# A two-layer conditioned transformer on one core: gates by transfers, new load and engine orders, the second context prepared in the first feed-forward block

## Chip, cores and metric

One Trainium2 chip, the kernel runs on one core. The metric is the device time of one execution in microseconds (us).

## The reference

16 batch entries of 64 tokens, 128 features, 16 heads of 8. Two layers, each of self-attention, cross-attention to one shared context, and a feed-forward of width 512. Layer 0 shifts and scales each norm by projections of `cond` and turns queries and keys by a rotary table. Layer 1 modulates the norms of self-attention and feed-forward by `silu(cond) @ W_mod`, multiplies those two outputs by gates from the same product, and has plain norms in the cross-attention, of the tokens and of the context:

```python
# layer 0
x = x + attn(rope(q(adaln(x))), rope(k(...)), v(...)) @ sa_out_w.T   # self
x = x + attn(rope(q(adaln(x))), rope(k(context)), v(context)) @ ca_out_w.T
x = x + gelu(adaln(x) @ w1.T + b1) @ w2.T + b2
# layer 1
x = x + gate_a * (self_attn(ln(x) * (1 + scale) + shift) @ W_proj + b_proj)
x = x + cross_attn(q = ln(x) @ W_qc, k, v = ln(context) @ W_kvc) @ W_cproj + b_cproj
x = x + gate_m * (gelu_tanh(mod(ln(x)) @ W_mlp1 + b) @ W_mlp2 + b)
```

## The kernel before

Two batch entries make a pair of 128 token rows, so there are 8 pairs. The six blocks (SELF0, CROSS0, FFN0, SELF1, CROSS1, FFN1) of 8 pairs each make 48 items g = 0 to 47. A software pipeline runs over steps t = -2 to 53. In step t each engine executes, in an order written out by hand in its own loop `for t in steps()`, one stage of up to eight different items: statistics of item t+2 (VectorE, L675), normalising of t+1 (L690; for items 2 to 15 ScalarE does it, L504), the transpose of t (`turn_input`, TensorE, L864) and its modulation (`modulate`, ScalarE, L474), the projections of t-1 (`project`), the scores of t-2, the column maxima of t-3 (`column_maxima`, L725, and `join_maxima`, L733), subtraction of the maxima from the scores, exponentials and weighing of the values of t-4 (`take_maxima`, `exponentials`, `weigh_values`), division by the sums, transpose and copy of the output of t-5 (`divide`, `turn_output`, `copy_output`), and the block's output product and residual of t-6. In feed-forward blocks the first product is that of t-2, the second that of t-5. GpSimd spreads the queries over head blocks (`spread_q`, QM), raises the variances to the power -1/2 (rstd) and adds biases. An engine is in order, so a wait at one instruction holds back all that stand behind it; semaphores are counted up once per operation.

The maxima pass through a transfer: VectorE writes `mx`, SyncE sends it to `flat` (L363), and `take_maxima` (L947) of the next step subtracts it in PSUM by a matmul. The exponential of an item reads two of the four banks of the tile `ST_ps`, and the scores of the item two later go to the same two.

The places that the change touches:

- Start. SyncE loads pair 0 of x, weights and then the other seven pairs; ScalarE's queue loads `condT`, `vec`, `const` (with the identity that transposes need), `few`, `sel`, `row` and `bias_rep`. TensorE runs `raise_clock(3)`, three products of 512 columns on ones, then in step -1 the first modulation and `raise_clock(2)`; the transpose of item 0 is in step 0. VectorE normalises item 0 in step -1, and behind it takes the statistics of item 1, which wait for the other pairs of x. GpSimd clears `ctx_VM` in step -1.
- Gates. `modulation_dit` and `rows` (TensorE, step 21 = `DIT_STEP`) make the layer-1 modulation and 16 gate rows with their bias; `set_rows` splits the rows into two parts of a shorter format, and `gates` (steps 22 to 25) spreads them by products with `pairs` over the 64 rows of each entry, from where `spread_gates` (VectorE, L636) copies them to `gate_rep`. These use bank 2 of `ST_ps`.
- Second context. In CROSS1 each item carries its context pair along: statistics, rstd, normalising, transpose and copy are done for x and for ctx (`sources`, second tile of `z` and `xnT`), and `project` makes q, k and v; ScalarE adds the bias of q and k (L517) and places v in `VM` (L533, four copies).
- Order. ScalarE modulates item t before it copies the output of t-5. VectorE takes statistics of t+2 behind normalising and rotary.

## Time and profile before

| what | us |
|---|---|
| median of three runs | 205.76 (205.12 to 206.4) |
| the profiled execution's own time | 204.38 |
| its span, first to last instruction | 202.6 |
| TensorE busy in the span | 185.9 |
| VectorE, ScalarE, GpSimd busy | 153.7, 127.6, 124.2 |

The profiled execution took 1.78 us more than its span, for what lies around it. Busy time of TensorE counts modelled ends, so two products side by side overlap in it. Lines are those of the kernel listed above; L821 is the helper that issues nearly all matmuls, so those are told apart by their tiles. A matmul of 32-bit data is recorded as two passes, hence "x8" for four matmuls.

### The profile page before, as it was taken

To read this page: it belongs to the slowest core of one execution; us is meant where nothing else is said; L and a number is where in the kernel's file an instruction comes from. 1 tells how busy PE (TensorE), PEld (TensorE's weight loads), DVE (VectorE), ACT (ScalarE), POOL (GpSimd) and SP (SyncE) were. 2 spreads that over 40 slices of the span, in tenths; PEclk is the share of its full clock that TensorE was granted. 3 is DMA by queue.
4 is the path that set the end of the run, shared out by engine and by line. 5 is a ranking of instruction groups with operands and counts; after the bars stand their busy time and mean duration, and the time that the engine had idled before them with its cause. 6 is when DMAs were issued, how large, how long until landed. Compare 5 with 4: busy or idle time off the path is not lost.

```text
span 202.6 us, 6026 instructions
## 1 busy us (share of the span) xinstructions
PE 185.9 (92%) x2038; PEld 135.8 (67%) x2038; DVE 153.7 (76%) x494; ACT 127.6 (63%) x373; POOL 124.2 (61%) x197
## 2 busy tenths in 40 slices
PE   7799699999999998989999899999999999886994
PEld 3386467665765765769789476665776767675994
DVE  6477987889998999663565887999999988953533
ACT  2256576666466445388568877777656777469861
POOL 6467375556776775313045987888888866725520
PEclk9999999999999999996999999999999999999999
DMA  5995000000000000000000000000000000000001
GB/s 146 338 400 151 5 5 2 5 5 5 5 2 8 2 5 2 5 5 3 0 0 0 5 2 6 3 6 3 5 2 6 2 8 2 5 2 5 27 27 55
DMA packets 7512, 6.41 MB, mean 32 GB/s; under 512 B 2853, under 2 KB 6185, under 8 KB 7482
## 3 DMA queue, kind: packets, MB, share of 16 engines
q1 hardware_dynamic: 6864, 5.51, 9.0%
q10 hardware_dynamic: 618, 0.52, 0.8%
q8 instruction: 17, 0.28, 0.6%
q14 instruction: 13, 0.11, 0.2%
HBM read 5.23 MB, written 0.52 MB: 28 GB/s over the span
## 4 chain that ended last, share of the span: by engine, by line
PE 58%; DVE 17%; issue 9%; ACT 8%; DMA 5%; SPq 1%; DVEq 0%; ACTq 0%
PE ST_ps L821 17%; PE O_ps L821 14%; PE QK_ps L821 10%; PE ST_ps L955 7%; PE VY_ps L821 5%; DVE mk L731 3%; ACT P L555 3%; DMA x<-in_x 3%; DMA flat<-mx 2%; PE O_ps L983 2%; PE T_ps L873 2%; DVE turned L712 2%; ACT xnT L498 2%; DVE stats L681 2%; DVE o L763 1%
## 5 line engine op out<-in xcount | busy, mean ns | idle before, releaser
L399 POOL TENSOR_TENSOR QM<-qkT,const 128x512 f32<-128x512 f32 x64 | 65.5, 1044 | 34.3 <-DVE qkT L723 13.9
L555 ACT ACTIVATE P<-ST_ps 128x1024 f32<-128x1024 f32 x32 | 32.8, 1025 | 47.4 <-PE ST_ps L955 47.4
L408 POOL TENSOR_TENSOR rstd<-var,minus_half 128x1 f32<-128x1 f32 x56 | 30.9, 558 | 31.5 <-DVE var L687 31.5
L731 DVE TRANSPOSE_TENSOR_REDUCE mk<-ST_ps 128x32 f32<-128x1024 f32 x32 | 40.0, 1250 | 3.0 <-PE ST_ps L821 3.0
L821 PEld LDWEIGHTS O_ps<-VM,P 128*64 128x64 f32 x768 | 24.4, 138 | 19.4 <-issue 19.4
L821 PE MATMUL QK_ps<-xnT,w 128*128 128x128 f32 x224 | 33.7, 286 | 0.7 <-ACT hT L577 0.7
L498 ACT ACTIVATE xnT<-T_ps,mod_shift,mod_scale 128x64 f32<-128x64 f32 x80 | 28.2, 412 | 5.3 <-DVE mod_shift L614 3.8
L821 PEld LDWEIGHTS QK_ps<-xnT,w 128*128 128x128 f32 x224 | 28.9, 196 | 1.8 <-issue 1.0
L821 PE MATMUL O_ps<-VM,P 128*64 128x18 f32 x768 | 26.7, 212 | 1.2 <-ACT oT L565 1.2
L821 PE MATMUL ST_ps<-QM,qkT 64*64 64x512 f32 x192 | 26.3, 615 | 0.7 <-ACT P L555 0.7
L955 PE MATMUL ST_ps<-flat,negsel 128*128 128x512 f32 x64 | 23.5, 448 | 3.3 <-DMA flat<-mx 3.3
L699 DVE TENSOR_SCALAR z<-x,mv,rstd 128x128 f32<-128x128 f32 x34 | 14.6, 428 | 2.5 <-POOL rstd L408 2.2
L873 PE MATMUL T_ps<-const,z 128*128 128x128 f32 x56 | 14.6, 284 | 1.9 <-ACT xnT L498 1.9
L681 DVE BATCH_NORM_STATS2 stats<-x 128x6 f32<-128x128 f32 x48 | 13.7, 285 | 2.1 <-DMA x<-in_x 2.1
L741 DVE TENSOR_TENSOR mx<-mk 32x32 fp32r<-32x32 f32 x64 | 13.1, 205 | 2.0
L533 ACT ACTIVATE VM<-QK_ps 64x64 f32<-64x64 f32 x64 | 14.3, 223 | 0.6
L955 PEld LDWEIGHTS ST_ps<-flat,negsel 128*128 128x128 f32 x64 | 9.5, 188 | 5.2 <-DMA flat<-mx 4.4
L983 PE MATMUL O_ps<-const,o 128*128 128x128 f32 x32 | 10.2, 318 | 2.8 <-DVE o L763 2.5
L821 PE MATMUL VY_ps<-w,oT 128*128 128x128 f32 x64 | 12.7, 280 | 0.0
L780 DVE TENSOR_TENSOR x<-x,VY_ps 128x128 f32<-128x128 f32 x28 | 8.0, 287 | 5.9 <-PE VY_ps L821 5.3
L873 PEld LDWEIGHTS T_ps<-const,z 128*128 128x128 f32 x56 | 7.9, 141 | 6.8 <-DVE z L699 2.7
L821 PEld LDWEIGHTS O_ps<-ctx_VM,P 128*64 128x64 f32 x256 | 8.2, 138 | 6.3 <-issue 6.3
(91 smaller groups left out, 312.0 us busy)
## 6 DMA issues: line engine op xcount, KB each, us to landing
w<-in_w SPq DMA_DIRECT2D x2, 512.0 KB, 9.3
w<-in_w SPq DMA_DIRECT2D x2, 384.0 KB, 5.3
ctxT<-in_ctxT SPq DMA_DIRECT2D x1, 512.0 KB, 7.9
w<-in_w SPq DMA_DIRECT2D x2, 256.0 KB, 8.8
ctx<-in_ctx SPq DMA_DIRECT2D x1, 512.0 KB, 11.5
flat<-mx SPq DMA_DIRECT2D x32, 8.0 KB
out_x<-x SPq DMA_DIRECT2D x8, 64.0 KB, 1.6
x<-in_x SPq DMA_DIRECT2D x1, 448.0 KB, 6.1
```

Source lines behind the costliest of these rows:

```text
L399: nc.gpsimd.tensor_tensor(QM[:, a % 3, b], q, hp_mask, ALU.mult).then_inc(qm_ready, 1)
L408: nc.gpsimd.tensor_tensor(rstd[:, g % 2, i:i + 1], var[:, g % 2, i:i + 1], minus_half[:], ALU.pow).then_inc(rstd_done, 1)
L498: i = nc.scalar.activation(xnT[:, g % 3, 0, b], T_ps[:, S * b:S * b + S], ACT.Identity, scale=mod_scale[:, k, 2 * p + b:2 * p + b + 1], bi ...
L533: i = nc.scalar.activation(VM[at:at + 64, m % 4, b, :, VC * h2:VC * h2 + HD], value_tile(g)[64 * b:64 * b + 64, 64 * h2:64 * h2 + 64].rear ...
L555: nc.scalar.activation(P[:, a % 2].rearrange("p b h s -> p (b h s)"), ST_ps[:, 1024 * (a % 2):1024 * (a % 2) + 1024], ACT.Exp, scale=SCALE ...
L681: nc.vector.bn_stats(stats[:, g % 2, i], src[:, p]).then_inc(stats_done, 1)
L699: nc.vector.tensor_scalar(z[:, g % 2, i], src[:, p], mv[:, g % 2, i, 0:1], rstd[:, g % 2, i:i + 1], ALU.subtract, ALU.mult).then_inc(z_rea ...
L731: nc.vector.tensor_reduce(mk[:, a % 2], ST_ps[:, 1024 * (a % 2):1024 * (a % 2) + 1024].rearrange("p (j q) -> p q j", q=32), AX.X, ALU.max, ...
L821: return nc.tensor.matmul(out, lhsT, rhs, start=first, stop=last)
L873: mm = nc.tensor.transpose(T_ps[:, 128 * i:128 * i + 128], z[:, g % 2, i], ident)
L955: i = nc.tensor.matmul(ST_ps[:, at:at + 512], negsel[:, b], flat[:, a % 2], start=False, stop=True, skip_group_check=True)
L983: nc.tensor.transpose(O_ps[:, 384:512], o[:, a % 2], ident).then_inc(o_turned, 1)
```

## The change

- Context: keys and values of CROSS1 are made for all eight pairs in FFN0, steps 18 to 24 (`CONTEXT_STEP` = 18): VectorE takes the statistics of four pairs each in steps 18 and 19, GpSimd raises all eight variances at once (step 20), VectorE normalises four pairs each in steps 20 and 21, TensorE turns them in steps 21 and 22 into banks 1 and 3 of `ST_ps`, VectorE copies them into `ctxT`; in steps 23 and 24 TensorE makes the keys of four pairs with one product of 512 columns and their values with four of 128; ScalarE adds the key bias and places one half of the values, VectorE the other half, in `ctx_kT` and `ctx_VM`. CROSS1's items then have one norm, one transpose and only q, and read `ctx_kT` and `ctx_VM` as CROSS0's do.
- Gates: the rows (without a bias product; VectorE adds a loaded `gate_bias`) and the modulation are made one step earlier, in step 20, ahead of the scores and the first product. 16 transfers from SyncE, ahead of the maxima transfer of the first SELF1 item, each spread one row over 64 partitions of `gate_rep`. `few`, `row`, `pairs` and the products and copies of gates go.
- Loads: `const` is first in ScalarE's queue, `few` and `row` are gone, `bias_rep` moves to SyncE behind `wmod`; the output weights `o0` move from the first part of the weights to the second.
- Start: `raise_clock` 2 and 1 in place of 3 and 2; the transpose of item 0 is in step -1, ahead of the first modulation; GpSimd clears `ctx_VM` in step 0.
- Order: ScalarE copies the output of t-5 ahead of modulating t; VectorE takes the statistics of t+2 ahead of normalising t+1 and of the rotary.

The diff, cut to its core, first the constants, the transfers, GpSimd and ScalarE:

```diff
-DIT_STEP = 21
+DIT_STEP = 20
+CONTEXT_STEP = 18
...
-W_PARTS = [(0, W_COLS["o0"][1]), (W_COLS["q1"][0], W_COLS["o1"][1]), (W_COLS["w1_2"][0], W_COLS["w2_2"][1]),
+W_PARTS = [(0, W_COLS["v0"][1]), (W_COLS["o0"][0], W_COLS["o1"][1]), (W_COLS["w1_2"][0], W_COLS["w2_2"][1]),
...
+            def spread_gates():
+
+                sp.wait_ge(rows_ready, 1)
+                for q in range(PAIRS):
+                    for b in range(2):
+                        n = 2 * q + b
+                        sp.dma_start(gate_rep[64 * b:64 * b + 64, q].rearrange("p n d -> p (n d)"),
+                                     gate[n:n + 1].unsqueeze(1).broadcast_to([1, S, 2 * D])).then_inc(gate_loaded[q], 16)
+
...
             sp.dma_start(ctx[:], ctx_d.rearrange("(p t) d -> t p d", p=PAIRS)).then_inc(loaded["ctx"], 16)
             for a in range(len(ATTN_ITEMS)):
 
+                if a == 2 * PAIRS:
+                    spread_gates()
                 sp.wait_ge(mx_ready, 2 * a + 2)
...
+                if t == 0:
                     clear_context_values()
+                if t == CONTEXT_STEP + 2:
+                    invert_context_deviations()
...
         def _(act):
+            act.dma_start(const[:], const_d).then_inc(loaded["const"], 16)
             act.dma_start(condT[:], condT_d).then_inc(loaded["vec"], 16)
             act.dma_start(vec[:], vec_d).then_inc(loaded["vec"], 16)
-            act.dma_start(const[:], const_d).then_inc(loaded["const"], 16)
-            act.dma_start(few[:], few_d).then_inc(loaded["few"], 16)
             act.wait_ge(sel_cleared, 1)
             act.dma_start(sel[0:4].rearrange("p b c -> p (b c)"), few_d[0:4, F_SEL:F_SEL + 256]).then_inc(loaded["sel"], 16)
-            act.dma_start(row[:], row_d).then_inc(loaded["row"], 16)
-            act.dma_start(bias_rep[:].rearrange("p n d -> p (n d)"),
-                          row_d[0:1, R_FB2:R_FB2 + 4 * D].broadcast_to([128, 4 * D])).then_inc(loaded["bias"], 16)
+            act.dma_start(gate_bias[:], row_d[0:1, R_GA:R_GA + 2 * D].broadcast_to([B, 2 * D])).then_inc(loaded["gate_bias"], 16)
             act.wait_ge(loaded["vec"], 32)
             nc.scalar.activation(silu_e[:], condT[:], ACT.Exp, scale=-1.0).then_inc(silu_exp, 1)
...
+            def bias_late_keys(n):
+
+                act.wait_ge(late_k_done, n + 1)
+
+                act.wait_ge(s_done, 2 * PAIRS)
+                nc.scalar.activation(ctx_kT[:, 4 * n:4 * n + 4].rearrange("p a b s -> p (a b s)"), late_bank(0),
+                                     ACT.Identity, bias=vec[:, V_K4:V_K4 + 1]).then_inc(late_k_ready, 1)
...
+            def place_late_values(n):
+
+                act.wait_ge(late_v_done, n + 1)
+
+                act.wait_ge(av_done, 2 * PAIRS)
+                for h2 in range(2):
+                    to, values = late_values(h2, 0, n)
+                    i = nc.scalar.activation(to, values, ACT.Identity)
+                i.then_inc(late_v_left, 1)
+
...
                 if attn(t - 4):
                     exponentials(t - 4)
+                if attn(t - 5):
+                    copy_output(t - 5)
                 if valid(t):
                     modulate(t)
-                if attn(t - 5):
-                    copy_output(t - 5)
...
+            def set_gates():
 
...
+                dve.wait_ge(loaded["gate_bias"], 16)
+                nc.vector.tensor_tensor(gate[:], ST_ps[:, 1024:1536][0:16, 256:512], gate_bias[:], ALU.add).then_inc(rows_ready, 1)
 
```

Then VectorE and TensorE:

```diff
+                pairs_of = range(4 * n, 4 * n + 4)
+                for q in pairs_of:
+                    nc.vector.bn_stats(ctx_stats[:, q], ctx[:, q]).then_inc(ctx_stats_done, 1)
+                for q in pairs_of:
+                    dve.wait_ge(ctx_stats_done, q + 1)
+                    nc.vector.bn_aggr(ctx_mv[:, q], ctx_stats[:, q]).then_inc(ctx_mv_done, 1)
+
...
+            def normalise_context(n):
+
+                dve.wait_ge(ctx_rstd_done, 1)
+                for q in range(4 * n, 4 * n + 4):
+                    i = nc.vector.tensor_scalar(ctx[:, q], ctx[:, q], ctx_mv[:, q, 0:1], ctx_rstd[:, q:q + 1],
+                                                ALU.subtract, ALU.mult)
+                i.then_inc(ctx_z_ready, 1)
...
+            def copy_turned_context(n):
+
+                dve.wait_ge(ctx_t_done, n + 1)
+
+                dve.wait_ge(ctx_v_done, 2)
+                nc.vector.tensor_copy(ctxT[:, 4 * n:4 * n + 4].rearrange("p a b s -> p (a b s)"),
+                                      late_bank(n)).then_inc(ctx_turned, 1)
...
+                if valid(t + 2):
+                    statistics(t + 2)
                 if valid(t + 1) and not scaled(t + 1):
                     normalise(t + 1)
                 if attn(t - 1) and kind(t - 1) in ROPE:
                     rope(t - 1)
                     rope_sum(t - 1)
-                if valid(t + 2):
-                    statistics(t + 2)
                 if t in (1, 2):
                     rope_context(t - 1)
+                if t in range(CONTEXT_STEP, CONTEXT_STEP + 2):
+                    context_statistics(t - CONTEXT_STEP)
+                if t == CONTEXT_STEP + 1:
+                    context_variances()
+                if t in range(CONTEXT_STEP + 2, CONTEXT_STEP + 4):
+                    normalise_context(t - CONTEXT_STEP - 2)
+                if t in range(CONTEXT_STEP + 3, CONTEXT_STEP + 5):
+                    copy_turned_context(t - CONTEXT_STEP - 3)
+                if t in range(CONTEXT_STEP + 5, CONTEXT_STEP + 7):
+                    place_late_values(t - CONTEXT_STEP - 5)
+                if t == DIT_STEP:
+                    set_gates()
+                    set_modulation_dit()
 
         @block.tensor
...
+            def rows():
+
                 wait(pe, p_ready, attention_index(FFN0 * PAIRS))
...
-                pe.wait_ge(loaded["row"], 16)
-                for n, (part, r) in enumerate(((2, R_GA), (5, R_GM))):
...
+                for n, part in enumerate((2, 5)):
+                    i = matmul(ST_ps[:, 1024:1536][0:16, 256 + 128 * n:384 + 128 * n], siluT[:], wmod[:, 128 * part:128 * part + 128])
                 i.then_inc(rows_ps_done, 1)
...
                 if k == CROSS0:
                     parts = [("q", xin, 0), ("qs", xin, 128)]
...
+            def turn_context(n):
+
+                pe.wait_ge(ctx_z_ready, n + 1)
+                pe.wait_ge(p_ready, 2 * PAIRS)
+                for j in range(4):
+                    i = nc.tensor.transpose(late_bank(n)[:, 128 * j:128 * j + 128], ctx[:, 4 * n + j], ident)
+                i.then_inc(ctx_t_done, 1)
+
+            def project_late_context(n):
+
+                pe.wait_ge(w_loaded[CROSS1], 16)
+                pe.wait_ge(ctx_turned, 2)
+                wait(pe, late_k_ready, n)
+                matmul(late_bank(0), wt("k4"), ctxT[:, 4 * n:4 * n + 4].rearrange("p a b s -> p (a b s)")).then_inc(late_k_done, 1)
+                wait(pe, late_v_left, n)
+                wait(pe, late_v_right, n)
+                for j in range(4):
+                    i = matmul(late_bank(1)[:, 128 * j:128 * j + 128], ctxT[:, 4 * n + j].rearrange("p b s -> p (b s)"), wt("v4"))
+                i.then_inc(late_v_done, 1)
...
-            raise_clock(3)
+            raise_clock(2)
...
-                if valid(t):
-                    if t == 0:
-                        pe.wait_ge(loaded["const"], 16)
+                if t == -1:
+                    pe.wait_ge(loaded["const"], 16)
+                    turn_input(0)
+                if valid(t) and t > 0:
...
+                if t == DIT_STEP:
+                    rows()
+                    modulation_dit()
...
                     modulation(0, 2)
-                    raise_clock(2)
...
+                if t in range(CONTEXT_STEP + 3, CONTEXT_STEP + 5):
+                    turn_context(t - CONTEXT_STEP - 3)
+                if t in range(CONTEXT_STEP + 5, CONTEXT_STEP + 7):
+                    project_late_context(t - CONTEXT_STEP - 5)
```

VectorE's order at the very start, from its last memset to the first modulation, before:

```order
L784 MEMSET flat 128x1024
L681 BN_STATS stats<-x 128x6
L684 BN_AGGR mv<-stats 128x2
L687 TENSOR_SCALAR var<-mv 128x1
L699 TENSOR_SCALAR z<-x,mv,rstd 128x128
L681 BN_STATS stats<-x 128x6
L684 BN_AGGR mv<-stats 128x2
L687 TENSOR_SCALAR var<-mv 128x1
L612 TENSOR_SCALAR mod_scale<-VY_ps,vec 128x16
```

and after the change:

```order
L877 MEMSET flat 128x1024
L731 BN_STATS stats<-x 128x6
L734 BN_AGGR mv<-stats 128x2
L737 TENSOR_SCALAR var<-mv 128x1
L731 BN_STATS stats<-x 128x6
L734 BN_AGGR mv<-stats 128x2
L737 TENSOR_SCALAR var<-mv 128x1
L791 TENSOR_SCALAR z<-x,mv,rstd 128x128
L672 TENSOR_SCALAR mod_scale<-VY_ps,vec 128x16
```

The normalising of item 0 (z) stood between the statistics of items 0 and 1; now it stands behind both.

TensorE's order from step 20, starting with the transpose of an attention output (O_ps from const and o), to the end of step 22, with the turn and second attention product of the next steps left out at "..."; before:

```order
L983 MATMUL O_ps<-const,o 128x128
L821 MATMUL QK_ps<-xnT,w 128x128 x4
L873 MATMUL T_ps<-const,z 128x128
L821 MATMUL VY_ps<-w,oT 128x128
L821 MATMUL O_ps<-w,hT 128x128 x4
L821 MATMUL ST_ps<-xnT,w 128x128 x4
L821 MATMUL ST_ps<-siluT,wmod 128x16 x4
L821 MATMUL ST_ps<-wmod,siluT 16x128
L821 MATMUL ST_ps<-row,few 16x128
...
L821 MATMUL VY_ps<-w,hT 128x128 x4
L821 MATMUL QK_ps<-xnT,w 128x128 x4
L821 MATMUL ST_ps<-gate,pairs 128x256 x4
```

and after the change:

```order
L1091 MATMUL O_ps<-const,o 128x128
L922 MATMUL ST_ps<-wmod,siluT 16x128 x2
L922 MATMUL ST_ps<-siluT,wmod 128x16 x4
L922 MATMUL QK_ps<-xnT,w 128x128 x4
L956 MATMUL T_ps<-const,z 128x128
L922 MATMUL VY_ps<-w,oT 128x128
L922 MATMUL O_ps<-w,hT 128x128 x4
L922 MATMUL ST_ps<-xnT,w 128x128 x4
L1011 MATMUL ST_ps<-const,ctx 128x128 x4
...
L922 MATMUL ST_ps<-xnT,w 128x128 x4
L922 MATMUL ST_ps<-ctxT,w 128x512
L922 MATMUL ST_ps<-w,ctxT 128x128 x4
```

The modulation (ST_ps from siluT and wmod) went ahead of the first product of step 20, the turned context (ST_ps from const and ctx) stands in its old place and again in step 22, and the gate products gave way to keys (128x512) and values (from w and ctxT) in steps 23 and 24.

## Rows read from the trace of the kernel before

**Rows 1.** The profile page: busy time of each engine; GB/s in 40 slices of the span

```profile
PE 185.9 (92%) x2038; PEld 135.8 (67%) x2038; DVE 153.7 (76%) x494; ACT 127.6 (63%) x373; POOL 124.2 (61%) x197
...
GB/s 146 338 400 151 5 5 2 5 5 5 5 2 8 2 5 2 5 5 3 0 0 0 5 2 6 3 6 3 5 2 6 2 8 2 5 2 5 27 27 55
```

**Rows 2.** Chain of waits (start us, us, what): layer-0 self-attention, then cross-attention, then layer-1 cross-attention

```profile
34.26 0.33 PE O_ps L983
...
38.99 0.33 PE O_ps L983
...
71.53 1.03 ACT P L555
...
75.44 1.03 ACT P L555
...
144.17 0.33 PE O_ps L983
...
152.75 0.33 PE O_ps L983
```

**Rows 3.** Timeline of the start (start us, us, engine, operation; idle before it, releaser)

```profile
1.44 5.05 PE L821 MATMUL ST_ps<-warm 128*128 128x512 f32 x6 [1.44 <-DVE warm L782]
...
4.00 2.03 POOL L434 MEMSET ctx_VM<- 128x2304 f32 x1
4.09 2.01 DVE L699 TENSOR_SCALAR z<-x,mv,rstd 128x128 f32<-128x128 f32 x1 [0.74 <-POOL rstd L408]
...
8.20 0.29 DVE L681 BATCH_NORM_STATS2 stats<-x 128x6 f32<-128x128 f32 x1 [2.09 <-DMA x<-in_x]
...
9.31 0.70 ACT L498 ACTIVATE xnT<-T_ps,mod_shift,mod_scale 128x64 f32<-128x64 f32 x2 [3.82 <-DVE mod_shift L614]
...
10.32 1.13 PE L821 MATMUL QK_ps<-xnT,w 128*128 128x128 f32 x8
```

**Rows 4.** Timeline of one step of layer-0 self-attention, VectorE alone

```profile
35.53 0.69 DVE L712 TENSOR_TENSOR turned<-QK_ps,const 128x512 f32<-128x512 f32 x1 [0.57 <-PE QK_ps L821]
...
36.60 0.28 DVE L681 BATCH_NORM_STATS2 stats<-x 128x6 f32<-128x128 f32 x1
...
37.21 1.25 DVE L731 TRANSPOSE_TENSOR_REDUCE mk<-ST_ps 128x32 f32<-128x1024 f32 x1
```

**Rows 5.** Waits, whole span, then 20:50 us (waited for: us in total, times, longest)

```profile
PE O_ps L821 <- ACT oT L565: 2.3, 4, 0.7
...
PE O_ps L983 <- DVE o L763: 1.3, 5, 0.5
```

**Rows 6.** Timeline around the first feed-forward block's beginning, TensorE

```profile
91.38 2.05 PE L821 MATMUL QK_ps<-xnT,w 128*128 128x128 f32 x8 [0.34 <-ACT hT L577]
...
96.04 0.96 PE L821 MATMUL ST_ps<-siluT,wmod 128*128 128x16 f32 x8
...
98.21 0.33 PE L873 MATMUL T_ps<-const,z 128*128 128x128 f32 x1
```

**Rows 7.** Groups by line and shape (busy us, mean ns; idle before, releaser)

```profile
L821 PE MATMUL ST_ps<-ctxT,w 128*128 128x512 f32 x8 | 3.9, 606 | 0.0
...
L699 DVE TENSOR_SCALAR z<-ctx,mv,rstd 128x128 f32<-128x128 f32 x8 | 3.0, 370 | 0.0
L821 PE MATMUL ST_ps<-gate,pairs 16*128 16x256 f32 x16 | 2.9, 301 | 0.0
L639 DVE COPY gate_rep<-ST_ps 128x512 f32<-128x512 f32 x4 | 2.8, 692 | 3.7 <-PE ST_ps L821 3.7
...
L681 DVE BATCH_NORM_STATS2 stats<-ctx 128x6 f32<-128x128 f32 x8 | 2.2, 270 | 0.0
...
L821 PE MATMUL O_ps<-w,ctxT 128*128 128x128 f32 x16 | 2.1, 275 | 0.0
```

**Rows 8.** Chain of waits: the two maxima transfers that TensorE waited for after 110 us

```profile
114.83 1.98 DMA flat<-mx
...
127.06 2.61 DMA flat<-mx
```

More of the change, by code:

```diff
@@ L135, in valued_index @@
     block, pair = divmod(g, PAIRS)
-    return sum(k in (SELF0, SELF1, CROSS1) for k in KINDS[:block]) * PAIRS + (pair if KINDS[block] in (SELF0, SELF1, CROSS1) else 0)
+    return sum(k in (SELF0, SELF1) for k in KINDS[:block]) * PAIRS + (pair if KINDS[block] in (SELF0, SELF1) else 0)
 ATTN_ITEMS = [g for g in range(N_ITEMS) if KINDS[g // PAIRS] in ATTN]
-VALUED_ITEMS = [g for g in ATTN_ITEMS if KINDS[g // PAIRS] != CROSS0]
+VALUED_ITEMS = [g for g in ATTN_ITEMS if KINDS[g // PAIRS] in (SELF0, SELF1)]
 FFN_ITEMS = [g for g in range(N_ITEMS) if KINDS[g // PAIRS] not in ATTN]
@@ L173, in build @@
         siluT = sb("siluT", [D, B])
-        gate = sb("gate", [B, 2, 2 * D], F32R)
-        pairs = sb("pairs", [B, PAIRS * 2 * S], F32R)
+        gate = sb("gate", [B, 2 * D])
         gate_rep = sb("gate_rep", [128, PAIRS, 2, D])
@@ L234, in build @@
         rows_ready = sem("rows_ready")
[L235 to L237 removed]
+        gate_loaded = [sem(f"gate_loaded_{n}") for n in range(PAIRS)]
         sel_ready = sem("sel_ready")
@@ L405, in invert_deviation @@
                     wait(pool, z_ready, norms_before(g - 1))
-                for i in range(1 + (kind(g) == CROSS1)):
+                for i in range(1):
                     wait(pool, var_done, before + i + 1)
```

146 lines of the change are left out of this document (78 added, 68 removed).

## The prediction

> **What bounds the kernel now.** I read the page first: TensorE is busy 185.9 of the span's 202.6 us and no other engine above 153.7 [rows 1]. So what takes matmuls off it can pay everywhere, and work moved to others pays only where they are waited for. The chain of waits then tells what sets the length of a step; I read it by stage, from one instruction to its twin a step later. In layer 0's self-attention the output transpose comes every 38.99 - 34.26 = 4.73 us, and VectorE alternates with TensorE: rotary, sum, statistics, maxima, division, then TensorE's transpose and projection, then the rotary again. In cross-attention of layer 0 the exponential comes every 75.44 - 71.53 = 3.91 us; between two of them lie scores, weighing and maxima on TensorE, a loop that nothing in this change shortens. In layer 1's cross-attention two steps take 152.75 - 144.17 = 8.58 us, 4.29 each, and the chain passes through VectorE's division [all rows 2]. The start is a straight line: warm-up, load of x, statistics, modulation, first projection at 10.32 [rows 3].
>
> The sum is made against the profiled execution, 204.38 us; the median is 205.76, so I add 1.38 at the end. About 1% is what a measurement of this kernel tells from no change.
>
> **A, the start: +2.0.** Before, the statistics of item 1 wait for the seven pairs of x until 8.20, the modulation follows, item 0 is modulated at 9.31 and TensorE projects at 10.32, 2.12 us behind the load. The z of item 0 was ready long before (4.09 + 2.01 = 6.10) [rows 3]. Now z of item 0 stands behind those statistics, and TensorE's transpose of item 0 and the first modulation behind that z. So behind the load come: statistics 0.6 (36.60 to 37.21 [rows 4]), z 0.3 to 0.4, the transpose 0.3, the modulation products and two small VectorE operations, ScalarE's 0.70; then the transpose of item 1, in front of the projection, needs the z of item 1, and that stands behind one more set of statistics. GpSimd's 2.03 us memset now starts right after rstd of item 1, that is at about 8.2 + 0.7 + 0.6 = 9.5, and ends at 11.5. A z beside this memset took 2.01 us instead of 0.37 (3.0 us for 8 of them, [rows 7]) and ended with it [rows 3]. So item 1's z ends at about 11.6 and the projection starts at 11.9: +1.6.
>
> The Trainium skill ("SBUF — State Buffer", "SBUF: two separate sides") says that GpSimd and some VectorE modes take a shared port by a lock for a whole instruction. The trace's 2.01 us agrees. By that rule the memset is moved from a z with slack to one without; without it the +1.6 would be about +1.2.
>
> Against this the load lands earlier: 88 KB of `few` and 64 KB of weights no longer lie ahead of x; at 338 GB/s in that slice [rows 1] that is 0.45, I take -0.4 (bounds 0 and -1.0, if small pieces cost more than bytes). And TensorE, which ran from 1.44 without a pause, now stops after two warm products until z, at about 9. Its six passes of 512 columns took 5.05 us, 0.84 each [rows 3]; the context's passes of the same width, right behind, 0.49 (3.9 for 8 [rows 7]). Eight passes of 128 columns took 1.13 at 10.32 and 2.05 at 91.38 [rows 3, 6]: two clock levels, 1.2 and 2.4 GHz. If it needs the same 5 us of work again from 9 on, it is slow until 14 and loses half of 11.9 to 14, 1.05. It may also have stayed fast. I take +0.8, bounds 0 and +2.5 (twice as long at the low level). A = 1.6 - 0.4 + 0.8 = +2.0, bounds +0.3 and +4.1.
>
> **B, statistics ahead of the rotary: -1.4.** In the self-attention of layer 0 VectorE waits 0.57 for the projection ahead of the rotary, and then spends 0.6 on statistics between the rotary's sum and the next maxima [rows 4]. These 0.6 now fall into the wait. What is late next is TensorE: in this stage it waits for the division 1.3 us in 5 steps by its own rows [rows 5], 0.26 each, and up to the 0.57. I take 0.35 in each of the four full steps of 4.73, 1.4; bounds 0.5 and 2.2.
>
> **C, the output copied first: -0.9.** In four steps TensorE's weighing waits for ScalarE's copy of the last output, 2.3 us in all [rows 5], because the copy stands behind the modulation. They are the two last exponential steps of either layer's attention. In the later one of each pair ScalarE must then load a table and make a gelu that TensorE waits for (0.34 at 91.38 [rows 6]); the order of its own work doesn't shorten that sum. So two pay, 2.3 / 4 = 0.58 each less what the transfer of the maxima then leaves: -0.9, bounds 0 and -1.2. Elsewhere the copy moves no wait.
>
> **D, first feed-forward block: +1.2.** Removed from TensorE: modulation and rows at their old place, 98.21 - 95.9 = 2.3 [rows 6], and 16 passes for the gates, 2.9 busy [rows 7], 2.7 without overlaps; 5.0. Added: eight transposes at the 0.11 to which neighbouring passes are spaced, 0.9; two products of 512 columns for keys (4 passes of 0.49), 2.0; 16 passes for values as the first context's, 2.1 [rows 7]; 5.0. Modulation and shorter rows, 0.96 [rows 6] + 0.45, now stand in step 20, where TensorE waited 0.34 for gelu: 1.1 not hidden. VectorE gets two lots of statistics of four pairs, 1.45 each by half of 2.2 and the aggregates, which stand ahead of the divisions of items 14 and 15; in front of these it idled about a microsecond each. So the division is 0.5 to 1 late and the transpose behind it too, but it hides partly behind the same gelu. I count 0.1 on top: D = 5.0 - 5.0 + 1.1 + 0.1 = +1.2, bounds -0.6 (the slow level at 91.38, which costs some 1.7 where it falls on 3.4 us of matmuls, may go) and +2.5. VectorE's other additions (8 normalisings 3.0, two copies at 0.69, halves of values, against 2.8 of gate copies [rows 7]) fit in steps in which it is half idle. The 16 gate transfers go out while SyncE has nothing to send before 114.83 [rows 8]: nothing, or the wait at the first SELF1 residual if they were 10 us late.
>
> **E, cross-attention of layer 1: -2.7.** Per item a transpose, k and v (0.11 + 0.22 + 0.22) leave TensorE, four ScalarE copies, one rstd, and on VectorE statistics 0.27 and a z of 0.37 with their aggregates [rows 7]. VectorE was the bound at 4.29; less about 0.5 of spaced work it would be 3.8, TensorE 3.7. Next is the exponential loop at 3.91 [rows 2], or, where gates delay `join_maxima`, the maxima transfer: 1.98 in one wait, 2.61 in the other [rows 8], with 1.8 from the start of maxima to the end of `mx`; 3.8 to 4.4. I take 4.05 in the eight gated steps and 3.91 in two more: 8 x 0.24 + 2 x 0.38 = 2.7, bounds 0.9 (4.2 and 4.2) and 3.8 (3.91 throughout).
>
> Sum: 2.0 - 1.4 - 0.9 + 1.2 - 2.7 = -1.8. 204.38 - 1.8 = 202.6 for the profiled kind, 205.8 - 1.8 = 204.0 as a median.
>
> **Rivals.** 1. Cheap start (0.24): the clock stays up and x lands a microsecond earlier, A = +0.3, so 202.3. For it: the loads ahead shrink by half of ScalarE's queue. Against: z and the transpose are in line now whatever lands.
>
> 2. Slower (0.16): VectorE becomes the bound of steps 18 to 24. Its additions there are 2 x 1.45 + 3.0 + 1.4 + 1.6 (halves of values) = 8.9, against 2.8 and 0.8 removed: 5.3 net, of which D holds about 1. If each step's division or z is waited for, 4.2 us more: 208.2. For it: TensorE is in order and has a transpose needing z in each step. Against: a step of the block has 2.7 us and VectorE's regular share is 1.2. It decides where VectorE's work of one step passes TensorE's.
>
> 3. Cold start (0.08): A = +4.1, so 206.1. The Trainium skill ("TensorE: Matmul & The Clock Gate", "What's actually happening") says that an idle array returns to 1.2 GHz and must be busy again to rise. The six slow passes agree [rows 3]; TensorE's pause until z speaks for it.
>
> 4. The maxima transfer (0.07): every gated step waits 2.6 for it and E shrinks to 0.9: 205.8. Only one such wait of 2.61 is in the trace.
>
> **How the numbers follow.** My forecast of 204.0 has 0.45, its own range 202.4 to 205.6; the 1% line is 203.7, and a little under half of it lies below. Faster: 0.22 + 0.24 = 0.46; within 1%: 0.23 + 0.08 + 0.07 = 0.38; slower 0.16. The range takes in the cheap start and the unknowns of D and E: 201.0 to 207.2.
>
> **What would show it.** First projection at 11.5 to 12.5 instead of 10.32 (A; wrong if under 11), and the width of the first context passes. Layer-0 self-attention steps of about 4.4 (B). No wait of weighing for the copy ahead of the feed-forward blocks (C). From the first gelu's product to the first maxima of SELF1 about 1 us more than before (D); if over 3 more, with TensorE waiting for o or z, rival 2. Layer-1 cross-attention at 3.9 to 4.1 a step (E); at 4.3 with waits for `flat`, rival 4. The forecast is wrong if the early loss isn't there or the late gain is under 1 us.

## The result and the profile after

| | us |
|---|---|
| median after | 222.58 (222.43 to 224.54, 4 runs) |
| median before, on the same chip | 206.08 (205.12 to 206.47) |
| ratio | 1.0854 [1.0792, 1.0916] |
| profiled execution after | 222.56, span 220.8 |

The change makes the kernel 16.5 us slower; 204.0 was predicted. Some executions of a kernel fall into a slower state, so medians, ranges and ratios below are those of its other executions. From the page, in the same order as [rows 1]:

```profile
span 220.8 us, 5941 instructions
PE 186.2 (84%) x2002; PEld 134.5 (61%) x2002; DVE 163.0 (74%) x488; ACT 121.3 (55%) x338; POOL 122.3 (55%) x190
PE   6299699999899888899998006999898899897895
PEclk9999979999999999999999955899999999999999
GB/s 133 386 378 37 4 3 3 5 5 3 4 4 5 1 4 3 7 0 21 36 28 41 39 27 8 0 7 6 1 6 4 4 3 4 1 7 1 12 39 48
SPq L374 12%; PE ST_ps L922 9%; DMA flat<-mx 7%; DVE mk L823 6%; PE O_ps L922 5%; DVE mx L833 5%; PE QK_ps L922 5%; PE VY_ps L922 4%; PE ST_ps L1063 3%; DMA x<-in_x 3%; DVE x L873 3%; DVE stats L731 3%; DVE turned L804 3%; DVE rden L846 2%; DVE mv L734 2%
gate_rep<-gate SPq DMA_DIRECT2D x16, 64.0 KB, 8.2
```

TensorE is as busy as before, 186.2 against 185.9, so the loss is mostly waiting. It lies in two slices in which TensorE does nothing, with a low granted clock behind them, and the chain's largest line is new: SyncE's L374, which issues the gate transfers. The chain of that stretch, as [rows 2, 8] (start, length, what):

```profile
99.06 0.34 DVE gate L693
...
99.41 0.56 SPq L374
...
101.29 1.75 SPq L374
...
103.08 2.43 SPq L374
...
105.55 2.45 SPq L374
...
125.84 0.60 SPq L374
...
126.54 8.06 DMA flat<-mx
```

And the timeline there, with the idle time ahead of an instruction in brackets:

```profile
99.41 27.02 SPq L374 DMA_DIRECT2D gate_rep<-gate  x16
...
134.64 0.50 PEld L1063 LDWEIGHTS ST_ps<-flat,negsel 128*128 128x128 f32 x2 [14.64 <-DMA flat<-mx]
```

VectorE's gate rows are ready at 99.4. The first transfers are issued in 0.56 us each, later ones in up to 2.45, so SyncE is held for 27.02 us. The maxima of item 24, behind them in its queue, leave at 126.54 and take 8.06 us, where 1.98 and 2.61 were read before [rows 8]. The division by stretches (length; busy us of each engine; clock; DMA share; GB/s):

```profile
core 0: us, PE busy (x) PEld busy (x) DVE busy (x) ACT busy (x) POOL busy (x), PEclk, DMA share, GB/s
103.00:125.00 22.00, 17.66 (x135) 14.12 (x133) 15.11 (x46) 16.16 (x52) 13.13 (x21) 1.00 0.78 33
127.00:134.00 7.00, 0.00 (x0) 0.00 (x0) 0.00 (x0) 0.00 (x0) 0.00 (x0) 0.50 0.73 27
135.00:139.00 4.00, 4.00 (x19) 3.48 (x18) 0.00 (x0) 1.61 (x3) 0.00 (x0) 0.50 0.00 0
```

The transfer engines are 78% occupied and move 33 GB/s; at the start they moved 386. After the idle stretch TensorE runs at the lower of its two levels, 1.2 GHz, to 139.8.

To put the rest in its place I compare when TensorE starts the transpose of item g, read from both timelines (step t turns item t). The two last columns are kernels of the experiments below: `bounce` has other gate transfers, `best1` also the old start and most of VectorE's old order.

| item | before | after | after - before | `bounce` | `best1` |
|---|---|---|---|---|---|
| 4, end of the start | 24.82 | 27.84 | +3.0 | 28.21 | 25.41 |
| 5 | 28.77 | 33.05 | +4.3 | 33.77 | 29.51 |
| 9, end of SELF0's steps | 47.73 | 50.88 | +3.2 | 51.59 | 48.03 |
| 18, end of CROSS0's | 83.06 | 88.82 | +5.8 | 89.56 | 83.19 |
| 20 | 89.97 | 95.69 | +5.7 | 96.42 | 89.79 |
| 27, end of FFN0's | 112.55 | 117.35 | +4.8 | 118.09 | 111.28 |
| 28 | 117.41 | 135.66 | +18.3 | 123.38 | 116.57 |
| 29 | 121.81 | 142.01 | +20.2 | 127.77 | 120.96 |
| 41, end of CROSS1's | 172.94 | 191.50 | +18.6 | 177.23 | 169.11 |
| 47 | 191.42 | 209.68 | +18.3 | 195.42 | 187.38 |

So 13.4 us arise at one item (27 to 28) and 2.0 more at the next. Two others were not forecast: +1.3 at item 5, and +2.6 in CROSS0, a stage for which I had priced no effect. The first is in the start's timeline, beside [rows 3]:

```profile
1.44 3.78 PE L922 MATMUL ST_ps<-warm 128*128 128x512 f32 x4 [1.44 <-DVE warm L875]
8.50 0.29 DVE L731 BATCH_NORM_STATS2 stats<-x 128x6 f32<-128x128 f32 x1 [4.70 <-DMA x<-in_x]
9.12 0.34 DVE L791 TENSOR_SCALAR z<-x,mv,rstd 128x128 f32<-128x128 f32 x1
9.60 0.45 PE L956 MATMUL T_ps<-const,z 128*128 128x128 f32 x1 [4.38 <-DVE z L791]
10.56 2.06 PE L922 MATMUL ST_ps<-warm 128*128 128x512 f32 x2
11.66 0.34 DVE L791 TENSOR_SCALAR z<-x,mv,rstd 128x128 f32<-128x128 f32 x1
12.62 1.16 PE L922 MATMUL QK_ps<-xnT,w 128*128 128x128 f32 x5
```

The load of the other pairs ends at 8.50, not earlier than before (8.20). TensorE waits 4.38 us for z; two warm passes then take 2.06 us, over 1 us each, and end as the projection starts at 12.62. GpSimd's memset (9.82 to 11.84) stretches no z here: that of item 1 takes 0.34 at 11.66, and stands so late because VectorE waited 1.30 for the modulation product and then took another item's statistics. And a stretch at the low level follows at 27 us, which before did not have there (it had one of the same length from 91.3):

```profile
27.30:30.50 3.20, 3.20 (x17) 2.67 (x20) 2.71 (x7) 1.69 (x4) 2.15 (x4) 0.50 0.02 3
```

### The profile page after: what moved, and what is told of

The parts are those of the page before. It is cut to its first block, busy times and chain, and to the rows that moved or that the text cites. A ratio compares the mean times of both kernels' runs of the same rounds, so it can differ in the third digit from the quotient of the medians.

```text
span 220.8 us, 5941 instructions
## 1 busy us (share of the span) xinstructions
PE 186.2 (84%) x2002; PEld 134.5 (61%) x2002; DVE 163.0 (74%) x488; ACT 121.3 (55%) x338; POOL 122.3 (55%) x190
## 4 chain that ended last, share of the span: by engine, by line
PE 28%; DVE 27%; issue 16%; SPq 13%; DMA 10%; ACT 3%; POOL 2%; DVEq 0%; ACTq 0%; POOLq 0%
SPq L374 12%; PE ST_ps L922 9%; DMA flat<-mx 7%; DVE mk L823 6%; PE O_ps L922 5%; DVE mx L833 5%; PE QK_ps L922 5%; PE VY_ps L922 4%; PE ST_ps L1063 3%; DMA x<-in_x 3%; DVE x L873 3%; DVE stats L731 3%; DVE turned L804 3%; DVE rden L846 2%; DVE mv L734 2%
## 5 line engine op out<-in xcount | busy, mean ns | idle before, releaser
L445 POOL TENSOR_TENSOR rstd<-var,minus_half 128x1 f32<-128x1 f32 x48 | 27.0, 562 | 28.9 <-DVE var L737 28.8
L922 PEld LDWEIGHTS O_ps<-VM,P 128*64 128x64 f32 x512 | 16.2, 138 | 13.3 <-issue 13.3
L922 PEld LDWEIGHTS O_ps<-ctx_VM,P 128*64 128x64 f32 x512 | 16.3, 138 | 10.4 <-issue 10.0
L833 DVE TENSOR_TENSOR mx<-mk 32x32 fp32r<-32x32 f32 x64 | 19.1, 298 | 2.0
L922 PE MATMUL ST_ps<-QM,qkT 64*64 64x512 f32 x128 | 18.7, 630 | 0.4 <-issue 0.2
L922 PE MATMUL ST_ps<-QM,ctx_kT 64*64 64x512 f32 x128 | 17.7, 614 | 0.7 <-ACT P L614 0.7
L922 PE MATMUL O_ps<-ctx_VM,P 128*64 128x18 f32 x512 | 17.8, 212 | 0.1
L791 DVE TENSOR_SCALAR z<-x,mv,rstd 128x128 f32<-128x128 f32 x34 | 16.4, 482 | 2.0 <-POOL rstd L445 2.0
L922 PE MATMUL O_ps<-VM,P 128*64 128x18 f32 x512 | 17.8, 212 | 0.0
L956 PEld LDWEIGHTS T_ps<-const,z 128*128 128x128 f32 x48 | 6.9, 144 | 10.7 <-issue 7.0
L922 PE MATMUL VY_ps<-w,oT 128*128 128x128 f32 x64 | 12.5, 276 | 0.0
```

What stands on the lines that cost most here:

```text
L445: nc.gpsimd.tensor_tensor(rstd[:, g % 2, i:i + 1], var[:, g % 2, i:i + 1], minus_half[:], ALU.pow).then_inc(rstd_done, 1)
L791: nc.vector.tensor_scalar(z[:, g % 2, i], src[:, p], mv[:, g % 2, i, 0:1], rstd[:, g % 2, i:i + 1], ALU.subtract, ALU.mult).then_inc(z_rea ...
L833: nc.vector.tensor_tensor(mx[32 * c:32 * c + 32, a % 2], mk[64 * c:64 * c + 32, a % 2], mk[64 * c + 32:64 * c + 64, a % 2], ALU.max).then_ ...
L922: return nc.tensor.matmul(out, lhsT, rhs, start=first, stop=last)
L956: mm = nc.tensor.transpose(T_ps[:, 128 * i:128 * i + 128], z[:, g % 2, i], ident)
```

## The experiments

**Group 1: the gate transfers.** Theory: their source is slow, one partition's row of 1 KB read 64 times, so the queue fills and the maxima wait. Rivals: 16 issues are the cost whatever they read; or the wait is due to something else in this stretch.

`no_spread` leaves the 16 transfers out. The gates are the loaded bias alone, in one transfer of 1 MB during the start; their conditional part is left out.

```diff
+            sp.dma_start(gate_rep[:].rearrange("p q n d -> p q (n d)"),
+                         row_d[0:1, R_GA:R_GA + 2 * D].unsqueeze(1).broadcast_to([128, PAIRS, 2 * D])).then_inc(gate_loaded[0], 16)
...
-                if a == 2 * PAIRS:
-                    spread_gates()
```

> The changed kernel without its 16 gate transfers: gate_rep is filled once by a load at the start (the gates are then only the loaded bias; that part of the computation is left out). Theory T (the 16 transfers on SyncE's queue delay the first maxima transfer of layer 1's self-attention, and the idle TensorE then runs at the low clock): the 18.3 us between the transposes of items 27 and 28 become about 4.8, the low level after them goes, and the time falls from 222.6 by 13.5 + 1.9 to about 207. Rival R (the late context's work holds the stage up, the transfers only happen to lie there): above 215.

210.45 us, ratio 1.031 [1.0242, 1.0377]; items 27 to 28 in 5.24 us where after took 18.31. Nearly all of the 13.4 goes with the transfers. The time is 3.5 above the 207 expected; item 5 alone comes at 34.59, 1.5 later than in after.

`src_wide` and `src_dram` keep 16 transfers of 64 KB and only change what they read: 64 partitions of the weights, or a row in DRAM. The values of the gates are left out in the first, their conditional part in the second. The first also waits for the weights, which have long landed.

```diff
+                for k in range(3):
+                    sp.wait_ge(w_loaded[k], 16)
...
-                                     gate[n:n + 1].unsqueeze(1).broadcast_to([1, S, 2 * D])).then_inc(gate_loaded[q], 16)
+                                     w[64 * b:64 * b + 64, 256 * q:256 * q + 256]).then_inc(gate_loaded[q], 16)
```

```diff
-                                     gate[n:n + 1].unsqueeze(1).broadcast_to([1, S, 2 * D])).then_inc(gate_loaded[q], 16)
+                                     row_d[0:1, R_GA:R_GA + 2 * D].broadcast_to([S, 2 * D])).then_inc(gate_loaded[q], 16)
```

> The same 16 transfers in number, size and pieces of 1 KB, still from on-chip memory, but each of the 64 pieces is read from a partition of its own (out of the weights, so the gates' values are left out). Theory S (64 reads of one and the same partition are what is slow, about 500 ns for a piece): the pieces take under 100 ns, the 16 transfers go out at some 0.6 us each, and the time is about 207. Rival N (the number of pieces or a copy within on-chip memory is slow): SyncE needs over 20 us for the 16 again and the time stays at 222.

> The same 16 transfers, but each reads its row 64 times from DRAM (the bias alone; the gates' conditional part is left out). Theory S: a repeated read of one row from DRAM is not slow, pieces under 100 ns, time about 207. Rival: if reading one address again and again is slow wherever it lies, pieces take about 500 ns as from one partition and the time stays at 222.

209.65 and 209.35 us, a single run each. From the two pages, as the last line of after's:

```profile
gate_rep<-w SPq DMA_DIRECT2D x16, 64.0 KB, 2.0
```

```profile
gate_rep<-in_row SPq DMA_DIRECT2D x16, 64.0 KB, 4.5
```

Items 27 to 28 take 5.27 and 5.29 us, against 5.24 with no transfers at all. Sixteen issues with another source thus cost nothing that shows, so the count of issues is not the cause; where the bytes are read is. The trace's records of the single 1 KB pieces say the same: median 493 ns in after, 69 from 64 partitions, 182 from the DRAM row.

`bounce` makes the gates in full: the 16 rows go to a DRAM scratch in one transfer, and two transfers of 512 KB spread them.

```diff
+                sp.dma_start(gate_d, gate[:]).then_inc(gate_out, 16)
+                sp.wait_ge(gate_out, 16)
+                for b in range(2):
+                    sp.dma_start(gate_rep[64 * b:64 * b + 64].rearrange("p q n d -> p q (n d)"),
+                                 gate_d.rearrange("(q b) d -> b q d", b=2)[b:b + 1].broadcast_to([S, PAIRS, 2 * D])).then_inc(gate_loaded[0], 16)
```

> The gates in full, by three transfers: the 16 rows to DRAM in one, then one each for the two entries of a pair, which spread all eight pairs' rows over 64 partitions. Theory S: done some 8 us after the rows are ready, hidden in the feed-forward block, time as without the spread, about 207. Rival N: 1024 pieces take as long as before, 222.

208.26 us (208.01 to 208.99), ratio 1.0184 [1.0141, 1.0227]. The two transfers land in 6.2 us, 86 ns a piece at the median, and are through 12 us before the first maxima of SELF1. So some 14 of the 16.5 us (14.3 by the medians, 13.8 by the ratios) go once the rows are spread from DRAM in three transfers, and `src_wide` and `src_dram` say that the source is what counts in that; the rest of the change, with working gates, still loses 1.8%.

**Group 2: what in the rest loses**, each part undone in `bounce`. Ratios are to the kernel before on the same chip, here with a median of 204.42. `bounce` ran on another chip, so a difference to it is best taken between the ratios, where 0.01 is about 2 us.

`b_old_start`: 3 and 2 warm-ups, the transpose of item 0 in step 0, its z ahead of the second statistics, the memset in step -1. The new loads stay.

```diff
-                if valid(t + 2):
+                if valid(t + 2) and t != -1:
                     statistics(t + 2)
...
+                if t == -1:
+                    statistics(t + 2)
```

> On top of the gates by three transfers (208.3): the old start, that is 3 and 2 warm-up products, the transpose of item 0 in step 0, z of item 0 ahead of the statistics of item 1, ctx_VM cleared in step -1; loads as changed. Theory A (the new start costs 3.0 us up to the transpose of item 4, and the low clock level at its beginning and once more at 28 us another 1.3): the transpose of item 5 comes at about 28.8 instead of 33.8, and the time falls to 203.5 to 205. Rival (the loads in their new order are what is late): under 1 us gained.

205.79 us, 1.0053 [1.0012, 1.0094], 2.5 below `bounce` (2.7 by the ratios). The transpose of item 4 is at 25.25 (28.21 in `bounce`), that of item 5 at 30.77, behind a low-clock stretch that stays (25.8 to 29.2); 28.8 and 203.5 to 205 were expected. So the new start costs the 3.0 of its timeline up to item 4, but the stretch at 27 us isn't its doing. The new loads alone bring nothing, 25.25 against 24.82 before.

`b_old_dve`: the statistics behind the rotary again, in all steps.

```diff
-                if valid(t + 2):
-                    statistics(t + 2)
...
                     rope_sum(t - 1)
+                if valid(t + 2):
+                    statistics(t + 2)
```

> On top of the gates by three transfers (208.3): VectorE takes statistics behind normalising and rotary again in all steps. Theory V (the rotary, now 0.6 us later in a step, makes GpSimd's spreading of queries later, so that it runs beside VectorE's mx, which then takes 0.79 instead of 0.40 us, and fills VectorE to 4.18 us a step): steps of layer 0's cross-attention go from 4.18 back to 3.91, about -2.3 us for them, mx back to 0.40; self-attention of layer 0 from 4.33 back to 4.73, +1.1. The start gets z of item 0 early again, up to -1. Rival (cross-attention is longer because of ScalarE's order): no change there. Time 205 to 207.5.

205.2 us, 1.0042 [1.0012, 1.0072], 3.1 below `bounce` (2.9 by the ratios). SELF0's steps are back at 4.73, CROSS0's at 3.90 instead of 4.18. CROSS0's loss is thus the new order of VectorE. The start got no gain, item 4 comes at 29.71, 1.5 later than in `bounce`: the z of item 1 meets the memset and takes 2.02 us. But no low stretch follows at 27 us, so the two are level again at item 5 (33.65 and 33.77). The mechanism in CROSS0 is in the rows of `mx`, VectorE's sum in CROSS0, first of before, then of `bounce`, then of `b_old_dve` (ns min/median/max):

```profile
L741 DVE TENSOR_TENSOR mx<-mk x14: 179/182/185, 60.1 to 83.5; 32x32 fp32r<-32x32 f32 x14
```

```profile
L835 DVE TENSOR_TENSOR mx<-mk x14: 184/377/579, 60.6 to 86.8; 32x32 fp32r<-32x32 f32 x14
```

```profile
L835 DVE TENSOR_TENSOR mx<-mk x14: 180/182/186, 61.0 to 84.6; 32x32 fp32r<-32x32 f32 x14
```

And in the timeline of `bounce`:

```profile
60.08 1.04 POOL L438 TENSOR_TENSOR QM<-qkT,const 128x512 f32<-128x512 f32 x1
60.58 0.79 DVE L835 TENSOR_TENSOR mx<-mk 32x32 fp32r<-32x32 f32 x2
61.41 0.29 DVE L875 TENSOR_TENSOR x<-x,VY_ps 128x128 f32<-128x128 f32 x1
```

The rotary now stands behind 0.6 us of statistics, GpSimd's QM starts that much later, and VectorE's first `mx` runs into it: the two take 0.79 us instead of 0.40, and the chain of waits gives the first of them 0.57, so it ends at 61.15, as QM does at 61.12. VectorE then has hardly a gap left: its step in after's trace is this.

```profile
59.30 0.22 DVE L846 RECIPROCAL rden<-O_ps 128x16 f32<-128x16 f32 x1
59.55 0.29 DVE L855 TENSOR_TENSOR o<-O_ps,rden 128x128 f32<-128x128 f32 x1
59.87 0.79 DVE L833 TENSOR_TENSOR mx<-mk 32x32 fp32r<-32x32 f32 x2
60.69 0.29 DVE L873 TENSOR_TENSOR x<-x,VY_ps 128x128 f32<-128x128 f32 x1
61.02 0.29 DVE L731 BATCH_NORM_STATS2 stats<-x 128x6 f32<-128x128 f32 x1
61.34 0.18 DVE L734 BATCH_NORM_AGGREGATE mv<-stats 128x2 f32<-128x6 f32 x1
61.56 0.15 DVE L737 TENSOR_SCALAR var<-mv 128x1 f32<-128x1 f32 x1
61.64 0.42 DVE L804 TENSOR_TENSOR turned<-QK_ps,const 128x256 f32<-128x256 f32 x1
62.10 0.29 DVE L815 TENSOR_TENSOR qkT<-turned 128x128 f32<-128x128 f32 x1
62.31 1.24 DVE L823 TRANSPOSE_TENSOR_REDUCE mk<-ST_ps 128x32 f32<-128x1024 f32 x1
63.47 0.22 DVE L846 RECIPROCAL rden<-O_ps 128x16 f32<-128x16 f32 x1
```

From one reciprocal to the next are 63.47 - 59.30 = 4.17 us with no wait in them, 0.4 of which `mx` spends beside QM; without it VectorE would need about 3.8 by this estimate, under the 3.91 that the other loop takes.

The Trainium skill ("SBUF — State Buffer", "SBUF: two separate sides") says that a VectorE operation with two inputs in SBUF and a GpSimd one that reads SBUF exclude each other for a whole instruction; by that rule the trace agrees, since the first `mx` ends at 61.15, 0.03 us after QM.

`b_old_act`: ScalarE modulates ahead of the copy again.

```diff
-                if attn(t - 5):
-                    copy_output(t - 5)
                 if valid(t):
                     modulate(t)
+                if attn(t - 5):
+                    copy_output(t - 5)
```

> On top of the gates by three transfers (208.3): ScalarE modulates item t ahead of copying the output of t-5 again. If the new order pays what I forecast, this is 0.9 us slower (209.2), 0.4 of it at each end of the attention blocks. Rival (it pays nothing here, since VectorE sets the step, or the gain at the second feed-forward block alone, 0.4): 208.3 to 208.7. Rival 2 (it is the new ScalarE order that lengthens layer 0's cross-attention): 206.

207.91 us, 1.0187 [1.0123, 1.025], the same as `bounce`. The intervals are too wide to exclude 0.9 us, but the traces do: from item 18 to item 47 `b_old_act` takes 105.96 us and `bounce` 105.86. Why, TensorE's waits show, first `b_old_act` and then `bounce`, at the end of CROSS1 (the same two products):

```profile
185.69 1.11 PE L924 MATMUL O_ps<-ctx_VM,P 128*64 128x18 f32 x32 [0.67 <-ACT oT L626]
188.14 1.13 PE L924 MATMUL QK_ps<-xnT,w 128*128 128x128 f32 x8 [0.33 <-ACT hT L638]
```

```profile
186.20 1.11 PE L924 MATMUL O_ps<-ctx_VM,P 128*64 128x18 f32 x32
189.25 1.13 PE L924 MATMUL QK_ps<-xnT,w 128*128 128x128 f32 x8 [0.93 <-ACT hT L638]
```

0.67 + 0.33 against 0.93: the wait for the copy goes and comes back as one for gelu, at the next first product of the feed-forward block. At the end of CROSS0 it is the same: items 18 to 20 take 6.91 us with the old order and 6.86 with the new.

`best1` keeps what paid: `bounce` with the old start, and statistics first in steps 2 to 8 alone.

```diff
-                if valid(t + 2):
+                if valid(t + 2) and (2 <= t <= PAIRS):
                     statistics(t + 2)
...
+                if valid(t + 2) and not (2 <= t <= PAIRS):
+                    statistics(t + 2)
```

> Gates by three transfers, the old start, and the statistics ahead of the rotary only in steps 2 to 8, which hold layer 0's self-attention; elsewhere behind normalising and rotary. Theory: start as before (-4.3 us against the version with three transfers), self-attention at 4.35 a step kept, cross-attention at 3.91 (-2.3): 201.5 to 203, faster than the kernel before by 1 to 2%. Rival (normalising late costs in layer 1): up to 2 us more.

200.28 us (199.3 to 201.91), ratio 0.9818 [0.9723, 0.9913]: faster than both kernels, though the interval leaves open whether by more than 2%. CROSS0's steps are back at 3.91. SELF0's are not the 4.35 expected: from item 5 to 9 they take 4.87, 4.48, 4.58 and 4.59, where before had 4.78 and three of 4.73.

**Group 3: the parts of the start, the collision, the gates by products**, on `best1` but for one.

`best1_warm21` has only 2 and 1 warm-ups, `best1_z_late` only the new order: z of item 0 behind the statistics of item 1, the transpose in step -1, the memset in step 0.

```diff
-            raise_clock(3)
+            raise_clock(2)
...
-                    raise_clock(2)
+                    raise_clock(1)
```

```diff
-                if valid(t + 2) and (2 <= t <= PAIRS):
+                if valid(t + 2) and (t == -1 or 2 <= t <= PAIRS):
                     statistics(t + 2)
...
+                if t == -1:
+                    pe.wait_ge(loaded["const"], 16)
+                    turn_input(0)
```

> best1 with 2 and 1 warm-up products instead of 3 and 2, nothing else. Theory W (the low clock level at the start comes from TensorE's pause, not from the number of products): with z early there is no pause to speak of, the transposes of items 1 to 4 come within 0.5 us of best1, the time within 1 us of 201. Rival (the products taken away are what loses the clock): level low until 13 us or later, the transpose of item 4 1.5 to 3 us later.

> best1 with z of item 0 behind the statistics of item 1, its transpose in step -1 and ctx_VM cleared in step 0, but with 3 and 2 warm-up products. Theory Z (the line load, statistics, z, transpose, modulation is what the new start costs): the transpose of item 1 at 12.2 to 12.5 instead of 10.75, of item 2 at 16.5 to 17.5 instead of 14.7; the time 2 to 3 us above best1. Rival (only the warm-ups matter): within 1 us of best1.

`best1_warm21`: 202.91, ratio to before 0.9897 [0.9824, 0.997]. The transpose of item 4 comes at 27.30, 1.9 later than in `best1`, with the low level from 7.9 to 14.8. My theory, that the warm-ups matter little, missed; the rival held. `best1_z_late`: 204.83 (203.86 to 206.6), ratio 0.9988 [0.9927, 1.0049], 1.7% above `best1`; items 1 and 2 come at 12.17 and 16.88 as expected, item 4 at 27.61, 2.2 later, and item 5 at 33.15, 3.6 later, again behind a low stretch. Up to item 4 each part alone costs about 2 us and both together 3 (28.21 against 25.25), so they overlap.

`b_pool_swap` is `bounce` with GpSimd's rstd ahead of QM, to move QM against `mx`.

```diff
-                if attn(t - 2):
-                    spread_q(t - 2)
                 if valid(t + 1):
                     invert_deviation(t + 1)
+                if attn(t - 2):
+                    spread_q(t - 2)
```

> The version with three transfers (208.3), GpSimd makes rstd (and shift) ahead of the query spreading instead of behind it, so that the spreading is about 0.8 us later and lies beside VectorE's mx for longer. Theory P (an operation of VectorE with two inputs waits for GpSimd's to end): mx, now 0.38 on average in layer 0's cross-attention, gets longer, 0.5 or more, and the steps there pass 4.2; the time 209 to 212. Rival (mx is slow for another reason, or the step is VectorE's regular work): mx stays at 0.38 or falls, steps 4.1 to 4.2.

211.3 us, 1.0298 [1.0232, 1.0363], and in its trace:

```profile
L835 DVE TENSOR_TENSOR mx<-mk x14: 184/377/762, 59.8 to 86.8; 32x32 fp32r<-32x32 f32 x14
58.49 2.04 POOL L438 TENSOR_TENSOR QM<-qkT,const 128x512 f32<-128x512 f32 x2
59.81 0.98 DVE L835 TENSOR_TENSOR mx<-mk 32x32 fp32r<-32x32 f32 x2
```

QM later by another 0.2 makes `mx` longer by 0.19, 0.79 to 0.98, and the six steps from item 10 to 16 take 4.32 us each in place of 4.19. That speaks for the collision; it doesn't prove that the collision is all of CROSS0's loss. The swap also moves other waits, so the 1.1% between the kernels isn't the collision's price.

`best1_pe_gates` is `best1` with the gates by products and copies, as before the change, with the loads of `few` and `row` and the product for the bias that belong to them.

```diff
+                if t in range(DIT_STEP + 1, DIT_STEP + 5):
+                    gates(t - DIT_STEP - 1)
...
+                if t in range(DIT_STEP + 2, DIT_STEP + 6):
+                    spread_gates(t - DIT_STEP - 2)
```

> best1 with the gates spread by products and copies as in the kernel before, all else as best1. If transfers that go out in time are worth what TensorE no longer does (rows 0.8, gate products 2.7), this is 2.5 to 3.5 us slower than best1, about 204. Rival (that work was hidden in the feed-forward block): within 1 us of best1.

206.05 and 207.79 us, the second profiled: 5.8 and 7.5 above `best1`'s median on another chip, more than either guess. The transpose of item 28 is at 123.55 against 116.57: the products cost 7.0 us in FFN0, and 7.2 are left at item 47. A stretch at the low level is part of it:

```profile
92.10:98.70 6.60, 6.60 (x32) 6.60 (x33) 4.30 (x17) 3.28 (x10) 1.52 (x4) 0.50 0.01 2
```

TensorE is busy without a gap in it and at half speed, so about 3.3 us are the clock and the rest is work and waits. Gates by transfers are thus worth 5 to 7 us beside the second context, once their source is a quick one, 3.3 of it clock in the profiled execution. Whether the products bring on the low stretch can't be told from one profile.

## Why the prediction was wrong, point by point

**The gate transfers: the step that failed.** The prediction priced them at "nothing, or the wait at the first SELF1 residual if they were 10 us late". The wait was not at the residual, which needs the gates, but at the maxima, which need only SyncE's queue: they stand behind all 16 issues. Items 27 to 29 took 24.66 us in after and 9.68 in `bounce`, 15.0 of waiting and low clock; the medians give 14.3. That is the greater part of the 18.6 us by which the forecast was off. I had taken the free time of SyncE, up to 114.83, for room enough, and asked for the number of the transfers, not for their source. At 33 GB/s their 1.05 MB take 32 us; from 99.4 to 114.83 there are 15.4.

The Trainium skill ("SBUF — State Buffer", "Door 1: The DMA port swizzle (why `[64,N]` ≈ `[32,N]`)") says that a transfer's rate goes by how many of 16 ports its partitions reach, at 27.2 GB/s each. A one-partition source reaches one, so the estimate from that page is 64 KB / 27.2 = 2.4 us a transfer and 39 us for 16 one behind another. The trace agrees in single transfers: once the queue is full, issues take 2.43 and 2.45 us, and from 127 to 134 us 27 GB/s are moved. All 16 took 33 us, not 39, because the rate jumps for half a microsecond or so, to 113 GB/s at 110.0, 86 at 118.0 and 82 at 125.5. The bursts lie about 8 us apart, the time of four transfers; no run tests what makes them. It was the rule that spoke against this change, and the prediction did not weigh it.

**A, the start, forecast +2.0:** +3.0 at item 4. The first projection, forecast for 11.5 to 12.5, came at 12.62. One size was off: x landed no earlier (8.50 against the 7.8 that -0.4 implied). One link was wrong: item 1's z did not meet the memset, which ended at 11.84 and left its 0.34 as they were; TensorE was held by modulation and warm-up products at the low level, 9.84 to 12.62. The 1.3 more at item 5 belong to the low stretch at 27.2 to 30.6, which no term held and which, by `b_old_start` and `b_old_dve`, does not simply go with the start. At item 4 the 3.0 lie between the forecast and rival 3's +4.1.

**B, forecast -1.4:** the four steps of 4.73 became 4.33, 4.34, 4.59 and 4.57, -1.1. Most of that seems not to be the order's: these steps follow the long step 4 to 5 of the low stretch (5.21 us). From item 4 to 9 after takes 23.04 and before 22.91. In the traces without that stretch the new order takes 22.62 (`best1`) and 22.58 (`best1_warm21`), the old one 22.91 (before) and 22.86 (`b_old_dve`). So the order is worth 0.3 where the clock stays up; how much beside a low stretch, no run shows. VectorE is why: the 0.57 of waiting is used up, but `mx` takes 0.79 beside QM in these steps too (42.02 in after, 43.75 in `best1`), and then VectorE is the bound. What the term also left out is that the same edit acts in every stage: it costs CROSS0 2.6. The prediction followed it in SELF0 alone and called CROSS0 a loop that nothing in this change shortens; that something could lengthen it was not asked.

**C, forecast -0.9:** 0.1 at most. The prediction granted that gelu returns the gain in the later step of the pair, but took the two earlier ones for a gain. Nearly all of it came back at gelu (0.67 + 0.33 against 0.93).

**D, forecast +1.2:** -0.9 from item 20 to 27. The estimate of 5.0 removed and 5.0 added was not far off; with the low stretch of before at 91.38 gone, which I had kept as a bound of 1.7, the balance is on the other side. Without that 1.7 the work itself costs 0.8 more by this estimate, near the forecast; the gain is the clock's, so the sign is luck. Items 27 to 28 without the transfers take 5.24 to 5.29, 0.4 more. Rival 2, VectorE as the bound of steps 18 to 24, didn't come.

**E, forecast -2.7:** -1.6 between items 29 and 41, in place of 51.13 us 49.49. The steps lie between 3.91 and 4.40, 4.12 on the mean, where 4.05 was taken for the gated and 3.91 for the rest. With the old order of VectorE the same stretch takes 48.05 (`b_old_dve`) and 48.15 (`best1`), -3.0, and the last five steps of `best1` are 3.91 each: the forecast held for the context's part, and the new order takes 1.3 to 1.4 of it back.

The sum without the transfers: 3.2 (item 9, with B in it) + 2.6 - 0.9 + 0.4 - 1.6 - 0.3 (items 41 to 47) = +3.4, where the forecast was -1.8. `bounce` has +4.0 at item 47; 0.7 of it is its start, at item 9 already 0.7 behind after's.

## What to carry to other kernels

Price a transfer by where its bytes are read, not only by their number, and then look at what stands behind it in the queue that issues it: a small transfer on the critical path must not share a queue with a large one that is slow at its source. An order that fills a wait in one stage must be read in every stage that runs the same loop: statistics first paid 0.3 us in SELF0 where the clock stayed up and cost 2.6 in CROSS0. Undo each part of such a change by itself: here the start and VectorE's order outside SELF0 lose, ScalarE's order does nothing, and the rest, with repaired gate transfers, beats the kernel before by 1.8%.
